# A gated attention and mixture-of-experts block: the bias load, the weights' splits and the first tiles' rows are placed elsewhere

## The edit

Three things are placed elsewhere; nothing computed changes. The output bias gets a semaphore of its own, is loaded behind the first constants instead of among the last loads before step 0, and VectorE waits for it alone at the start of step 0. The four splits of the shared weights in the last step follow the exponentials 1, 4, 7 and 10 instead of 3, 7, 11 and 15, and the split of the first inputs comes one exponential earlier. Ahead of the routed tiles, ScalarE and VectorE split the rows of the first two tiles before the last expert's weights, and ScalarE's wait for the last store stands behind those rows.

```diff
-        N_REST = 16 * (2 * KC + 3)
+        N_REST = 16 * (2 * KC + 2)
...
                     sp.dma_start(raw(k_st[i][ROWS:ROWS + 2, :]).rearrange("r (p n) -> r p n", n=KW),
                                  ones_rows[:].rearrange("r (o n) -> r o n", o=1).to_broadcast([2, PAIRS, KW])
                                  ).then_inc(ones_loaded, 16)
+                sp.dma_start(bo_sb[:], bo.partition_broadcast(P)).then_inc(bo_loaded, 16)
...
-                        sp.dma_start(bo_sb[:], bo.partition_broadcast(P)).then_inc(rest_loaded, 16)
                         sp.dma_start(rw_sb[:], router_w.rearrange("(c p) n -> p c n", p=P)).then_inc(rest_loaded, 16)
...
# ScalarE, the last step
-                        if q == NCH - 1 and kind == "ST" and u % 4 == 3 and u < 16:
-                            high_weights(2 * (u // 4))
-                        if q == NCH - 1 and kind == "ST" and u == 13:
+                        if q == NCH - 1 and kind == "ST" and u % 3 == 1 and u < 12:
+                            high_weights(2 * (u // 3))
+                        if q == NCH - 1 and kind == "ST" and u == 12:
                             act.wait_ge(xT_loaded[0], 16)
                             s.copy(xT_hi[0][:], xT[0][:]).then_inc(xT_hi_ready, 1)
...
# VectorE, step 0
                         dve.wait_ge(tg_ready, 1)
-                        dve.wait_ge(rest_loaded, N_REST)
+                        dve.wait_ge(bo_loaded, 16)
...
# VectorE, the last step
-                        if q == NCH - 1 and kind == "ST" and u % 4 == 3 and u < 16:
-                            low_weights(2 * (u // 4))
-                        if q == NCH - 1 and kind == "ST" and u == 14:
+                        if q == NCH - 1 and kind == "ST" and u % 3 == 1 and u < 12:
+                            low_weights(2 * (u // 3))
+                        if q == NCH - 1 and kind == "ST" and u == 13:
...
# ScalarE, ahead of the tiles
-                for e in split_order[NCH - 1:]:
+                for e in split_order[NCH - 1:-1]:
                     if e == up_words + NCH:
                         act.wait_ge(act_used, NCH * HT)
-                    if e == NCH - 1:
-                        act.wait_ge(last_stored, 32)
                     high_w12(e)
...
                 turn_in(0, 0)
                 turn_in(1, 1)
+                act.wait_ge(last_stored, 32)
+                high_w12(NCH - 1)
                 silu(0, 0)
...
# VectorE, ahead of the tiles
-                for n in range(PRE + 1, E):
+                for n in range(PRE + 1, E - 1):
                     low_w12(n)
...
                 low_xs(0, 0)
                 low_xs(1, 1)
+                low_w12(E - 1)
                 hidden(0, 0)
```

More of the change, by code:

```diff
@@ L325, in flamingo_block @@
         wq_loaded, wk_loaded, wv_loaded = sem("wq_loaded"), sem("wk_loaded"), sem("wv_loaded")
-        rest_loaded, ones_loaded = sem("rest_loaded"), sem("ones_loaded")
+        rest_loaded, ones_loaded, bo_loaded = sem("rest_loaded"), sem("ones_loaded"), sem("bo_loaded")
         slots_cleared = sem("slots_cleared")
```

## What the kernel has to compute

```python
x = x + tanh(g_xattn[0]) * xattn(layernorm(x), ctx_1024, wq, bq, wk, bk, wv, bv, wo, bo)   # 16 heads of 16
x = x + tanh(g_ffn[0]) * ffn(layernorm(x), router_w, expert_bias, shared_w1..3, routed_w1..3)

def swiglu(x, w1, w2, w3):
    return silu(x @ w1) * (x @ w2) @ w3
# ffn: one shared expert of width 1024 for every token,
#      and the best 2 of 16 routed experts of width 256 by sigmoid(x @ router_w) + expert_bias, weighted by the sigmoid
```

## Baseline

| what | value |
|---|---|
| time, median of 3 (lowest, highest) | 895.41 us (893.74, 898.77) |
| the profiled execution: time, span | 892.71 us, 891.0 us |
| TensorE (PE) busy over the span | 797.1 us, 89% |
| VectorE (DVE), ScalarE (ACT), GpSimd (POOL) busy | 499.0, 353.8, 324.1 us |
| 60 to 75 us: PE busy, granted clock, DMA share | 6.78 us, 0.80, 0.78 |
| 75 to 110 us | 30.82 us, 0.84, 0.48 |
| 110 to 150 us | 39.06 us, 1.00, 0.56 |
| 323 to 342 us (the attention's last step) | 13.02 us, 0.82, 0.15 |
| 342 to 350 us | 6.33 us, 1.00, 0.00 |
| 636 to 649 us (ahead of the first tile's product) | 0.82 us, 0.62, 1.04 |
| 649 to 700 us (tiles) | 51.00 us, 0.96, 0.51 |

### Its profile

One profiled execution on the slowest core, in us unless ns is written; L12 is line 12 of the kernel. 1 busy time (PEld: TensorE's weight loads), 2 busy tenths in 40 slices (PEclk: granted clock), 3 DMA queues, 4 the chain that ended last, 5 costly groups with the idle time before them and its releaser, 6 DMA issues.

```text
span 891.0 us, 14606 instructions
## 1 busy us (share of the span) xinstructions
PE 797.1 (89%) x4180; PEld 612.4 (69%) x4181; DVE 499.0 (56%) x1291; ACT 353.8 (40%) x679; POOL 324.1 (36%) x343
## 2 busy tenths in 40 slices
PE   3784999999998979799999999999589999999981
PEld 2542666666665545588888888888468888888771
DVE  2572767767766544376334334335856666666651
ACT  2222666666664763433333333234622222222220
POOL 3001012012121111107777474366025555654544
PEclk9796999999999998899999999999889999999997
DMA  8963737747638310394341330313936655665576
GB/s 148 257 188 105 203 107 199 212 135 189 202 126 267 132 49 0 128 342 144 119 120 43 119 97 25 112 65 63 177 66 96 96 98 95 100 97 91 88 143 152
DMA packets 106998, 115.74 MB, mean 130 GB/s; under 512 B 35165, under 2 KB 85709, under 8 KB 106829
## 3 DMA queue, kind: packets, MB, share of 16 engines
q1 hardware_dynamic: 73624, 85.15, 33.3%
q0 software_dynamic: 16768, 18.95, 13.5%
q10 hardware_dynamic: 16565, 11.12, 4.7%
HBM read 61.67 MB, written 57.41 MB: 134 GB/s over the span
## 4 chain that ended last, share of the span: by engine, by line
PE 42%; DMA 8%; DVE 3%; issue 2%; ACT 1%; POOLq 1%; DVEq 0%; POOL 0%; ACTq 0%
PE bank L1741 12%; PE bank L1742 11%; PE bank L1743 11%; DMA sums<-ys,tile_home 7%; PE bank L1826 5%; DVE x_sb L1655 1%; PE bank L1803 1%; PE bank L1819 1%; DMA sums<-x_sb 1%; DVE act_s L1620 1%; POOLq L1434 1%; ACT act_s L1487 1%; ACT act_hi L1490 0%; DVE w_lo L1647 0%; DVE act_lo L1623 0%
## 5 line engine op out<-in xcount | busy, mean ns | idle before, releaser
L1443 POOL DMA_INDIRECT sums<-ys,tile_home x80 | 124.8, 1560 | 140.8 <-DVE ys L1696 88.4
L929 DVE TENSOR_REDUCE mx<-S 128x2 f32<-128x308 f32 x256 | 107.5, 470 | 44.9 <-PE S L1128 43.5
L746 ACT ACTIVATE probs<-S 128x512 f32<-128x512 f32 x160 | 89.7, 601 | 14.8 <-PE S L1140 7.1
L1741 PE MATMUL bank<-xT_hi,s_hi 128*128 128x512 f32 x240 | 94.2, 393 | 1.1 <-PEq L395 1.1
L1742 PE MATMUL bank<-xT_lo,s_hi 128*128 128x512 f32 x240 | 94.1, 392 | 0.0
L1743 PE MATMUL bank<-xT_hi,s_lo 128*128 128x512 f32 x240 | 93.4, 389 | 0.0
L1620 DVE TENSOR_TENSOR act_s<-act_s,bank 128x512 f32<-128x512 f32 x60 | 41.2, 687 | 90.4 <-ACT act_s L1487 90.3
L1419 POOL DMA_INDIRECT slots_x<-w,idx x64 | 66.4, 1038 | 58.0 <-DMA w<-xn_rows 35.3
L1741 PE MATMUL bank<-w_hi,xsT_hi 128*128 x160 | 71.4, 447 | 14.3 <-DVE xsT_lo L1675 14.3
L1487 ACT ACTIVATE act_s<-bank 128x512 f32<-128x512 f32 x60 | 35.8, 597 | 118.8 <-PE bank L1743 118.8
L1826 PE MATMUL bank<-w,hidT 128*128 x320 | 82.6, 381 | 0.4 <-DVE ys L1696 0.4
(11 more groups left out here) (200 smaller groups left out, 1589.2 us busy)
## 6 DMA issues: line engine op xcount, KB each, us to landing
q_st<-query_rows SPq DMA_DIRECT2D x48, 256.0 KB, 4.3
slots_x<-zeros SPq DMA_DIRECT2D x40, 256.0 KB, 4.5
xs<-slots_x ACTq DMA_DIRECT2D x78, 128.0 KB
w<-in_L_ffn_routed_w_dram SPq DMA_DIRECT2D x4, 1792.0 KB, 16.5
x_sb<-in_x_dram SPq DMA_DIRECT2D x8, 512.0 KB, 5.5
query_rows<-qh SPq DMA_DIRECT2D x16, 256.0 KB, 2.0
query_rows<-ql SPq DMA_DIRECT2D x16, 256.0 KB, 2.0
xn_rows<-xn2c SPq DMA_DIRECT2D x8, 512.0 KB, 5.4
```

The costliest lines, as they stand in the source:

```text
L746: s.activation(probs[:, g % 2, i, :], bank(q, "ST", u)[:], ACT.Exp, scale=SCALE).then_inc(probs_ready, 1)
L929: v.reduce_max(mx[:, t, :, p], bank(q, kind, u)[:, 0:2 * SK].rearrange("p (k i) -> p i k", i=2), AX).then_inc(sa_read, 1)
L1443: pool.indirect_dma_start(out=sums, out_offset=bass.IndirectOffsetOnAxis(ap=tile_home[i][:], axis=0), in_=ys[i][:], in_offset=None, comput ...
L1741: mm(out_, lhs_hi, rhs_hi, start=start, stop=False)
```

## Timing with the edit

New time over old: 0.9931, so faster.

The changed kernel takes 889.11 us (median of 8, 886.4 to 891.4), the kernel before 894.88 us beside it (8, 893.74 to 898.77): a ratio of 0.9931, 95% interval 0.991 to 0.9952. That is 5.8 us faster, where 883 us had been forecast, 12.4 us less than the 895.41 us of the three runs before. The profiled execution has a span of 885.1 us against 891.0 us, with TensorE busy for 797.9 us against 797.1 us, so the gain is in its gaps.

A forecast was written before the change was run, and what follows sets the result against it. TensorE was taken to bound the kernel: its work plus its gaps. Gains of 8.5 + 1.5 + 3 + 0.5 = 13.5 us, less 1 us for new waits, gave 883 us, 8 times in 10 between 878 and 888.

The forecast's parts named there:

- the bias's own load: Start of the attention's first step: VectorE's 9.31 us wait nearly all goes, 8.5 us, since the bias alone is there at once.
- 1.5 us of clock: Behind the first step's gap: the idle engine came back at a low clock, so work shortens by 1.5 us together.
- with the casts four units earlier the division finds VectorE free: Attention's last step: 2.5 us of TensorE's 3.05 us wait and 1 us of clock, less 0.5 us: 3 us gained.
- exponentials held up: Attention's last step: the denser casts on ScalarE delay exponentials, 0.5 us taken off the gain.
- new waits of the whole change: Whole kernel: waits that come up instead of those removed, 1 us taken off the summed gain.
- The third part: Ahead of the first routed tile: the rows' halves (0.75 us) leave the chain behind the store; 0.5 us of 10.91 us gained.
- this competition: Ahead of the first routed tile: the released loads compete with the store of the sums, so only 0.5 us is taken.
- The way named for a slower kernel: Full queues make the queries' landing a new 9 us wait, casts hold up exponentials, last store delayed: about 900 us; slower 0.02.
- the delayed store: Part of the slower case: the last store, ahead of the routed tiles, is delayed; no separate size given.
- Casts in the way of ScalarE's other work: Part of the slower case, attention's last step: casts of 1 us each hold up four exponentials.

## Review

### Why the prediction was right in direction and wrong in size

Forecast was 883 us, 12.4 us less than before, between 878 and 888 us; measured were 889.11 us, 5.8 us less.

**The main cause of the gain: the bias's own load.** VectorE had waited 9.31 us at the start of the attention's first step for the last of a group of loads, of which it needed only the bias, and TensorE 9.53 us behind it. With this part alone in the kernel the time was 885.59 us against 894.34 us, 8.75 us less. The prediction gave this part 10 us: 8.5 us of the wait and 1.5 us of clock, for the low clock that the idle engine comes back at. The start of step 1 came 8.9 us earlier in the mean of six profiled kernels with the part (108.88 to 111.75 us, mean 110.0 us) against two without it (119.02 and 118.87 us). The wait was sized right and the clock was not: GpSimd's first bias addition, right behind the gap, came 8.5 us earlier in the mean (68.43 to 71.30 us against 77.77 and 78.03 us), and from it to the second addition it was 40.4 to 41.3 us against 40.8 and 41.3 us, 0.4 us less in the mean, where 1.5 us had been put down. The start of step 1 is not the same in every execution: the six lie up to 2.9 us apart, with one and the same program up to there.

**The step that failed: "with the casts four units earlier the division finds VectorE free", worth 3 us.** The splits of the shared weights were looked at from the one wait that they would take away, at the last step's third division. Their new places were not laid over the order of VectorE's other work, and what they would cost there was put at no more than 0.5 us for exponentials held up (and 1 us for new waits of the whole change). VectorE takes its instructions in order, and the first and the last low part, which had stood behind the first and the second division, came to stand ahead of them, each waiting for a cast of ScalarE. TensorE then waited 2.54 us instead of 0.18 us for the first division and 4.28 us for the second, where the row of before shows no wait. The third's wait of 3.05 us did go, and with it the half-rate stretch behind it. Against the same kernel with the splits put back, the first two divisions lost 5.5 us and the third won 5.2 us (2.5 us of wait and 1 us of clock had been put down for it), so up to the output projection the kernel was only 0.3 us behind. The rest came there: the clock fell to 1.2 GHz for the projection, whose first eight products took 3.46 us instead of 1.97 us. Why it fell there is open. The whole part cost 2.0 us where 3 us of gain had been written down: from the same weighing to the last gates it was 69.8, 69.9 and 69.8 us in three kernels with the old places, and 71.8, 71.8 and 71.7 us in three with the new ones. The times are a weaker witness. The moved splits alone did make the kernel before slower, 899.02 us against 894.34 us, clear of the noise. But the changed kernel with the splits put back took 886.57 us at a ratio whose interval (0.9891 to 0.9931) overlaps that of the changed kernel (0.991 to 0.9952), and so do those of three kernels that kept the early casts (886.02, 886.33 and 887.1 us).

The order on VectorE made the waits at the two divisions: with the low parts behind the divisions again they fell to 0.2 us or nothing. Inside the 4.28 us the last low part itself took 2.47 us, where the others took 1.23 us; GpSimd's bias addition ran beside it, and no run took that away alone. The order is not the whole cost. In the two kernels that have the low parts behind the divisions and the casts still early, TensorE waited 0.9 us longer for a copy on ScalarE, which the earlier casts hold up, and the clock was low for longer, so the stretch took 72.0 and 74.8 us.

**The third part, given 0.5 us, cost 0.8 us.** Ahead of the first routed tile the rows' low parts were taken out of the chain behind the last store. They had not set the product's start: before, the first of them ended 0.33 us behind the last split, and the product started 0.69 us after that. The product came 1.01 us after the last split's end in both kernels, since TensorE reads the first tile's expert number between its wait and the product; with the read ahead of the wait the product came 0.15 us after the split. So nothing was won, and the tile loads that go out earlier now delayed the store's landing from 8.3 to 9.1 us after its start; with the loads held back it was 8.3 us again. The prediction had named this competition and took it off a gain that did not exist. With the loads held back and the read ahead of the wait together, it was 11.03 us from the last addition into `x_sb` to the product; what the read alone gives in the old order was not run. The same stretch was 12.4 to 12.5 us in four kernels with this part and 11.6 to 11.8 us in three without it. The store released ScalarE 9.1 us after its start in those four, and 8.2 to 8.5 us after it in the four kernels where no load of a tile went out beside it. The Trainium skill, DMA: Bandwidth & Descriptors, section Queues, rings and completion order, states that each engine goes round between the queue rows it has work for, packet by packet; the trace is in line with it, as two loads of ScalarE's queue (issued at 629.95 and 630.35 us) stood beside a store that SyncE's queue had begun to issue at 629.43 us.

**The sum as it came out:** 8.9 us won, 2.0 us and 0.8 us lost, makes 6.1 us, and 5.8 us were measured. That they meet so closely is in part luck: in the changed kernel's own profiled execution step 1 started 9.8 us earlier, and the routed tiles, from the first product to the last scatter, took 1.1 us longer. The tiles took 234.5 to 234.8 us in the three kernels with the splits moved on both engines and 232.7 to 234.2 us in the other five; no run tells whether that is more than chance, so the sum is good to about 1 us. The forecast's 12.5 us differ from it by 1.1 us at the bias, 5.0 us at the splits and 1.3 us at the tiles, less the 1 us held back for new waits.

**The way named for a slower kernel did not come true in its main part.** The full queues did not turn the first gap into a wait of 9 us for the queries. Of its two smaller parts the delayed store came true, at 0.8 us. Casts in the way of ScalarE's other work showed at 0.9 us only where the low parts were moved back; in the changed kernel itself the same copy was waited for 0.29 us.

### What to carry to other kernels

When work is moved along an engine that takes its instructions in order, list what it now stands ahead of, on both engines of a pair: a wait inside the moved work becomes a wait of everything behind it, and the wait that the move takes away is only one side of the sum. The instruction that the profile names as the releaser need not be what held the start: compare the time from the last release to the start with what the waiting engine itself still has to do, here the read of a register. A semaphore that a whole group of loads counts up makes its first user wait for the last of them; the user that is on the path deserves its own.

### What the runs showed of the hardware

The clock also fell at a place where no new gap stood before it. In all five kernels with the early casts the clock fell 0.2 to 0.4 us after the output projection's first product (3.41 to 3.54 us for its first eight products), in the three with the old places it did not (1.97 us), although the idle times just ahead of it are the same (0.90 us and 0.77 us). The kernels differ earlier, as in where the clock had last fallen and risen again: 314.8 to 321.6 us in the changed kernel, 324.1 to 331.0 us in the one with the splits put back. What makes the clock fall at the projection was not tested, and each kernel has one trace; so it is not shown that the early casts do it, and not merely the moment at which the projection starts. The Trainium skill, TensorE: Matmul & The Clock Gate, Part 1, says that the gate goes by how busy the array has been recently; the trace agrees where a gap stands before a stretch of low clock (4.28 us of waiting, then eight products in 1.94 us instead of 1.06 us).

A gap that was closed gave little when the clock was low around it: with two low parts one exponential later the third division's wait fell from 3.04 us to none, but from the weighing before it to its own products it was 12.6 us instead of 12.9 us. In the executions of one kernel time and clock went together as well, 881.96 us at a mean of 0.961 and 889.78 us at 0.951 for the kernel with all low parts late. VectorE's split of the weights took 2.46 to 2.49 us in the four kernels in which GpSimd's addition of the bias ran beside it for 1.4 us, 2.98 us where it did so for 1.9 us, 1.30 to 1.32 us where the two met for 0.2 us, and 1.22 or 1.23 us where GpSimd stood idle. No run moved the one without the other.

A change of 2 us in this kernel is better read from a stretch of the trace, which repeated within 0.2 us in three kernels of either kind, than from a time.
